# Queries and keys in channel order, stacked through HBM, in an attention block on one core

## The edit

q and k are projected with channels on the partitions and tokens along the free axis: per batch four products of 128 channels by 256 tokens for each of the two banks' halves (even channels of the pairs to be rotated in one half, odd ones in the other, by a permuted weight), 24 matmuls of 256 columns in place of 12 of 512 and two bias matmuls of 512. The biases are added in the rotation, which becomes eight VectorE operations of 256 columns in place of four of 512. The sum is split into an upper part (one ScalarE cast a bank) and a lower part (one GpSimd subtraction a bank) in `hl`. `put_half` writes these to an HBM buffer `stacked`, six stores of 256 KB a batch; `stack_in` reads them into the stacks, eight loads of 192 KB a batch and eight of 8 KB for the constant and mask rows. The 32 transposes and the 8 ScalarE copies are gone.

Stages are dealt out anew: the RMS norm runs four batches ahead, the pipeline begins one iteration earlier, two of the eight maxima of a batch (`AHEAD = 2`) are taken in its own iteration, and the output projection lags by two batches, so that the last two fall into the feed-forward. VectorE gives up five kinds of operation: the upper part of `hT`, the masked copy of v, the maxima's rows and the upper part of `onT` go to ScalarE, the product with the inverse sums to GpSimd. The row sums are read back from HBM in one load. In the setup the weights are split in nine strided pieces each on ScalarE and GpSimd, and the rotation tables and bias columns are turned by TensorE. The diff, cut to its core (the lists of the other engines' iterations are left out):

```diff
         hT = sb("hT", [P, 2, 2, KD, SEQ], F32R)
-        rot = sb("rot", [P, NT, 2, 2 * D])
...
+            def put_half(n, par, hn, c, a):
+                if live(n):
+                    wait(sp, (hi_ready, lo_ready)[a], 2 * n + c + 1)
+                    for u in range(2):
+                        wait(sp, stk_in[par][u], 96 * hn)
+                    for slot in (((0, 1), (2,)), ((1, 2), (0,)))[c][a]:
+                        sp.dma_start(stacked[par, c, slot].rearrange("e p n -> p e n"),
+                                     hl[:, par, a, c, :].rearrange("p (e n) -> p e n", e=2).bitcast(F32)).then_inc(half_put[c], 16)
+            def stack_in(n, par, hn, u):
+                if live(n):
+                    wait(sp, s2_done, 8 * (n - 2) + 4 * (u + 1))
+                    for c in range(2):
+                        wait(sp, half_put[c], 48 * (n + 1))
+                    done = stk_in[par][u]
+                    for j in range(2):
+                        for c in range(2):
+                            rows = stacked[par, c].rearrange("s e p n -> (s e) (p n)")
+                            g = 2 * j + u
+                            sp.dma_start((qst, kst)[c][STK * j + HD:STK * (j + 1), par, 4 * u:4 * u + 4, :].bitcast(F32),
+                                         rows[:, g * 32 * SEQ:(g + 1) * 32 * SEQ]).then_inc(done, 16)
+                    for row, stk, first_row in ((NB, qst, 0), (n, kst, 1)):
+                        src = mrows[bass.ds(row, 1), :].rearrange("(a b) n -> a b n", a=1)
+                        sp.dma_start(stk[first_row:P:STK, par, 4 * u:4 * u + 4, :].bitcast(F32),
+                                     src.to_broadcast([2, 4, SEQ])).then_inc(done, 16)
...
             def iteration(b, par, hb):
-                put_mixed(b - 1, 1 - par, 1)
+                f, s, odd = b + 2, b + 1, 1 - par
+                stack_in(s, odd, hb + par, 1)
                 if live(b):
...
-                get_mixed(b - 1, 1 - par, 1)
...
-                put_rsum(b - 1, 1 - par)
-                get_rsum(b - 1, 1 - par)
-                if live(b + 1):
+                put_mixed(b - 1, odd, 1)
+                if live(b) and live(b + 6):
+                    wait(sp, x_loaded[par], (hb + 3) * 16)
+                    load_x(b + 6, par)
+                get_mixed(b - 1, odd)
+                put_half(f, par, hb + 1, 0, 0)
+                put_half(f, par, hb + 1, 1, 0)
+                put_half(f, par, hb + 1, 0, 1)
+                put_rsum(b - 1, odd)
+                if live(s):
                     wait(sp, mrow_ready, 2 * b + 3)
-                    maxima_to_stacks(1 - par, 0)
+                    maxima_to_stacks(odd, 0)
+                put_half(f, par, hb + 1, 1, 1)
                 put_mixed(b, par, 0)
-                get_mixed(b, par, 0)
+                get_rsum(b - 1, odd)
+                stack_in(f, par, hb + 1, 0)
             pipeline(sp, iteration)
             put_mixed(NB - 1, 1, 1)
-            get_mixed(NB - 1, 1, 1)
+            get_mixed(NB - 1, 1)
...
+            def scale_mixed(n):
+                if live(n):
+                    wait(pool, mix_in, 32 * (n + 1))
+                    wait(pool, rsum_in, 32 * (n + 1))
+                    wait(pool, ont_ready, n)
+                    g.tensor_tensor(onf[:], on[:], rbc[:], ALU.mult).then_inc(on_f, 1)
...
+                def add(c):
+                    if live(f):
+                        wait(pool, rotated, 2 * f + c + 1)
+                        wait(pool, hi_ready, 2 * (f - 1) + c + 1)
+                        g.tensor_tensor(qk[:, c, :], rot[:, c, 0, :], rot[:, c, 1, :], ALU.add).then_inc(summed, 1)
+                def lower(c):
+                    if live(f):
+                        wait(pool, hi_ready, 2 * f + c + 1)
+                        g.tensor_tensor(hl[:, par, 1, c, :], qk[:, c, :], hl[:, par, 0, c, :].bitcast(F32), ALU.subtract).then_inc(lo_ready, 1)
...
-            def stack(n, par, u, w):
-                if live(n):
-                    t, keys = w // 2, w % 2
-                    src = bank((U_STK0, U_STK1)[u][w])[:].rearrange("p (i n) -> p i n", i=4)
-                    wait(act, tq_done[u], 4 * n + w + 1)
-                    wait(act, s2_done, 8 * (n - 2) + 4 * (u + 1))
-                    nc.scalar.copy((qst, kst)[keys][:, par, 4 * u:4 * u + 4, t * P:(t + 1) * P], src).then_inc(stk_ready[u], 1)
-            def hi(f, t):
+            def hi(f, par, c):
                 if live(f):
-                    wait(act, summed, 2 * f + t + 1)
-                    wait(act, tq_done[1], 4 * (f - 1) + 2 * t + 2)
-                    slots = tok[:, t].rearrange("p a h (s e) -> p a h s e", e=HD)
...
+            def maxima_row(n, u):
+                if live(n):
+                    wait(act, mt_done, 2 * n + u + 1)
+                    wait(act, max_in[u], 16 * n)
+                    nc.scalar.copy(mrow[32 * u:32 * u + 8, :], bank((U_MT0, U_MT1)[u])[32 * u:32 * u + 8, 0:SEQ]).then_inc(mrow_ready, 1)
+            def on_upper(n):
+                if live(n):
+                    wait(act, on_f, n + 1)
+                    wait(act, wo_done, n)
+                    nc.scalar.copy(onT[:, 0], onf[:]).then_inc(on_hi, 1)
...
-            def rotate(f, t):
+            def rotate(f, c, e):
                 if live(f):
-                    src = bank(U_QK[t])[:].rearrange("p (h e) -> p h e", e=HD)
-                    swap = bank(U_QK[t])[:].rearrange("p (h i two) -> p h i two", i=HD // 2, two=2)[:, :, :, ::-1]
-                    wait(dve, qk_done, 2 * f + t + 1)
-                    wait(dve, summed, 2 * (f - 1) + t + 1)
-                    v.tensor_tensor(rot[:, t, 0, :].rearrange("p (h e) -> p h e", e=HD), src,
-                                    rope_sb[:, 0, t:t + 1, :].to_broadcast([P, 2 * NH, HD]), ALU.mult)
-                    v.tensor_tensor(rot[:, t, 1, :].rearrange("p (h i two) -> p h i two", i=HD // 2, two=2), swap,
-                                    rope_sb[:, 1, t:t + 1, :].rearrange("p o (i two) -> p o i two", two=2)
-                                    .to_broadcast([P, 2 * NH, HD // 2, 2]), ALU.mult).then_inc(rotated, 1)
+                    src = bank(U_QK[c])[:, e * SEQ:(e + 1) * SEQ]
+                    col = bcol[:, 2 * c + e:2 * c + e + 1]
+                    if e == 0:
+                        wait(dve, qk_done, 2 * f + c + 1)
+                        wait(dve, summed, 2 * (f - 1) + c + 1)
+                    v.scalar_tensor_tensor(out=rot[:, c, 0, e * SEQ:(e + 1) * SEQ], in0=src, scalar=col, in1=turn[:, 0],
+                                           op0=ALU.add, op1=ALU.mult)
+                    a = v.scalar_tensor_tensor(out=rot[:, c, 1, (1 - e) * SEQ:(2 - e) * SEQ], in0=src, scalar=col, in1=turn[:, 1 + e],
...
-            def stack(b, n, u, w):
-                if live(n):
-                    t, keys, k = w // 2, w % 2, (U_STK0, U_STK1)[u][w]
-                    if u == 0 and keys == 0:
-                        wait(pe, tok_ready, 2 * n + t + 1)
-                    bank_free(pe, b, k)
-                    src = tok[:, t, keys].rearrange("p (i j) s -> p i (j s)", j=2).bitcast(F32)
-                    for i in range(4):
-                        a = nc.tensor.transpose(bank(k)[:, i * P:(i + 1) * P], src[:, 4 * u + i, :], ident[:])
-                    a.then_inc(tq_done[u], 1)
             def maxima_t(b, n, u):
...
-            def project_qk(b, f, par, t):
+            def project_qk(b, f, par, c):
...
-                    bank_free(pe, b, U_QK[t])
...
-                    for k in range(KD):
-                        mm3(bank(U_QK[t])[:], [hT[:, par, a, k, t * P:(t + 1) * P] for a in (0, 1)],
-                            [wqkv[:, a, k, 0:2 * D] for a in (0, 1)], k == 0, False)
-                    mm(bank(U_QK[t])[:], ones_r[:], brow_r[:, R_QK:R_QK + 2 * D], False, True).then_inc(qk_done, 1)
+                    bank_free(pe, b, U_QK[c])
+                    for e in range(2):
+                        for k in range(KD):
+                            a = mm3(bank(U_QK[c])[:, e * SEQ:(e + 1) * SEQ],
+                                    [wqkv[:, a, k, (2 * c + e) * P:(2 * c + e + 1) * P] for a in (0, 1)],
+                                    [hT[:, par, a, k, :] for a in (0, 1)], k == 0, k == KD - 1)
+                    a.then_inc(qk_done, 1)
             def project_v(b, s, par):
...
             def iteration(b, par, hb):
-                f, s, l, odd = b + 2, b + 1, b + 3, 1 - par
+                f, s, l, m, odd = b + 2, b + 1, b + 3, b + 4, 1 - par
                 def attend(p):
                     scores(b, par, p)
-                    scores_for_max(s, odd, p)
-                    if p == 0:
+                    if p < AHEAD:
+                        scores_for_max(b, par, hb, p + 8 - AHEAD)
+                    else:
+                        scores_for_max(s, odd, hb + par, p - AHEAD)
+                    if p == 1:
                         mix(b - 1, odd, 3)
```

(160 more changed lines are left out.)

388 lines of the change are left out of this document (165 added, 223 removed).

## The computation

```python
def _rmsnorm(x, weight):
    inv = jax.lax.rsqrt(jnp.mean(x * x, axis=-1, keepdims=True) + EPS_RMS)
    return x * inv * weight
...
cq = _activation_quant(c)
wq = _weight_quant(w_proj)
emb = jnp.einsum('btc,dc->btd', cq, wq) + b_proj
scale, shift = jnp.split(emb, 2, axis=-1)
xn = _rmsnorm(x, rms_weight)
return xn * (1.0 + scale) + shift
...
def _apply_rotary(x, sin, cos):
    xe, xo = (x[..., ::2], x[..., 1::2])
    re = xe * cos - xo * sin
    ro = xo * cos + xe * sin
    return jnp.stack((re, ro), axis=-1).reshape(x.shape)
...
residual = x
h = _ada_norm(x, cond, ln1_g, ln1_b, ada1_w, ada1_b)
q = _split_heads(h @ wq + bq)
k = _split_heads(h @ wk + bk)
v = _split_heads(h @ wv + bv)
sin, cos = _rotary_sin_cos(x.shape[1])
q = _apply_rotary(q, sin, cos)
k = _apply_rotary(k, sin, cos)
scores = jnp.einsum('bhqd,bhkd->bhqk', q, k) / np.sqrt(HD).astype(np.float32)
scores = jnp.where(attn_mask[:, None, None, :], scores, -jnp.inf)
attn = jax.nn.softmax(scores, axis=-1)
out = jnp.einsum('bhqk,bhkd->bhqd', attn, v)
out = out.transpose(0, 2, 1, 3).reshape(x.shape[0], x.shape[1], H)
x = residual + out @ wo + bo
residual = x
h = _ada_norm(x, cond, ln2_g, ln2_b, ada2_w, ada2_b)
ff = jax.nn.gelu(h @ ff_w1 + ff_b1, approximate=False) @ ff_w2 + ff_b2
return residual + ff
```

## Baseline

| | before |
|---|---|
| median of 3 runs | 642.64 us (640.84 to 642.71) |
| the profiled execution's own time | 641.92 us |
| its span in the trace | 640.1 us |
| TensorE busy | 568.4 us (89%) |
| VectorE busy | 438.2 us (68%) |
| ScalarE busy | 355.2 us (55%) |
| GpSimd busy | 349.6 us (55%) |
| mean granted TensorE clock | 0.983 |

### Profiler output for the unedited kernel

How to read it: one execution, slowest core, us unless ns; L and a number is a source line. 1 busy time by engine, 2 the same in 40 slices (tenths; PEclk the granted TensorE clock), 3 DMA queues, 4 the chain that set the end, 5 groups by cost and what they waited for, 6 DMA issues and landing times.

```text
span 640.1 us, 14365 instructions
## 1 busy us (share of the span) xinstructions
PE 568.4 (89%) x4957; PEld 461.6 (72%) x4957; DVE 438.2 (68%) x761; ACT 355.2 (55%) x649; POOL 349.6 (55%) x434
## 2 busy tenths in 40 slices
PE   4467699989989989989988998869799999999997
PEld 4155467666666666666666766637799999999997
DVE  6648788788788788778779886663455555454541
ACT  5243477677677677677676676556133333334331
POOL 2265655455465465365356454043677777767773
PEclk9989799999999999999999999989899999999999
DMA  8200012112111112112112011112000000000000
GB/s 275 105 2 1 8 38 78 52 58 67 50 60 61 50 59 66 46 59 68 43 59 68 29 60 52 45 53 69 18 25 26 18 33 16 16 33 16 16 34 34
DMA packets 34884, 31.42 MB, mean 49 GB/s; under 512 B 7266, under 2 KB 33522, under 8 KB 34852
## 3 DMA queue, kind: packets, MB, share of 16 engines
q1 hardware_dynamic: 34852, 30.99, 15.1%
HBM read 17.61 MB, written 12.85 MB: 48 GB/s over the span
## 4 chain that ended last, share of the span: by engine, by line
PE 48%; issue 19%; POOL 16%; DVE 9%; DMA 3%; ACT 2%; SPq 1%; DVEq 0%; POOLq 0%; ACTq 0%
PE mb L965 22%; PE s L965 17%; PE po L965 4%; POOL onT L400 3%; POOL tok L465 3%; POOL tok L466 3%; PE mb L1044 3%; DVE nmax L772 2%; POOL qk L442 2%; POOL rstd L477 1%; DVE xh L890 1%; DVE rot L789 1%; POOL X L429 1%; POOL var L474 1%; PE mb L1160 1%
## 5 line engine op out<-in xcount | busy, mean ns | idle before, releaser
L772 DVE TENSOR_REDUCE nmax<-s 128x4 f32<-128x1024 f32 x128 | 156.2, 1220 | 14.1 <-PE s L965 13.9
L549 ACT ACTIVATE prob<-s 128x1024 f32<-128x1024 f32 x128 | 132.4, 1034 | 48.4 <-PE s L965 48.1
L965 PE MATMUL s<-hT,tok 128*128 128x256 f32 x768 | 103.6, 285 | 0.0
L965 PEld LDWEIGHTS s<-hT,tok 128*128 128x128 f32 x768 | 96.2, 190 | 1.0 <-issue 0.8
L965 PE MATMUL mb<-w,qst 128*128 128x256 f32 x512 | 94.0, 281 | 2.0 <-POOL kst L514 2.0
L1044 PE MATMUL mb<-ident,tok 128*128 128x128 f32 x512 | 72.4, 286 | 11.8 <-POOL tok L467 10.8
L965 PEld LDWEIGHTS mb<-w,qst 128*128 128x128 f32 x512 | 78.9, 189 | 2.5 <-POOL kst L514 2.4
L965 PE MATMUL mb<-wqkv,hT 128*128 128x512 f32 (+1 forms) x384 | 79.9, 350 | 0.0
L1044 PEld LDWEIGHTS mb<-ident,tok 128*128 128x128 f32 x512 | 57.2, 145 | 30.8 <-issue 18.5
L442 POOL TENSOR_TENSOR qk<-rot 128x512 f32<-128x512 f32 x32 | 41.2, 1286 | 65.6 <-DVE rot L789 52.8
L965 PE MATMUL mb<-w,kst 128*128 128x256 f32 x256 | 71.6, 280 | 0.0
(11 more groups left out here) (137 smaller groups left out, 956.1 us busy)
## 6 DMA issues: line engine op xcount, KB each, us to landing
mixed<-oT SPq DMA_DIRECT2D x32, 256.0 KB, 2.1
X<-in_x SPq DMA_DIRECT2D x16, 256.0 KB, 2.9
on<-mixed SPq DMA_DIRECT2D x32, 128.0 KB
rbc<-rsums SPq DMA_DIRECT2D x32, 128.0 KB
out<-rot SPq DMA_DIRECT2D x16, 256.0 KB, 2.1
prob<-in_ada SPq DMA_DIRECT2D x2, 512.0 KB, 5.5
oT<-in_w SPq DMA_DIRECT2D x1, 1024.0 KB, 9.2
w_raw<-in_w SPq DMA_DIRECT2D x1, 1024.0 KB, 7.3
```

The source lines that it names most:

```text
L549: nc.scalar.activation(prob[:, (p // 2) % 2, 2 * (p % 2):2 * (p % 2) + 2].rearrange("p j t n -> p (j t n)"), s2[:].rearrange("p j t n -> p ...
L772: v.tensor_reduce(dst[:, 8 * u:8 * u + 2, :, i:i + 1], s1[:], AX.X, ALU.max, negate=True).then_inc(maxed, 1)
L965: return nc.tensor.matmul(o, lhs, rhs, start=start, stop=stop, skip_group_check=True)
```

## Forecast, written ahead of the run

The prediction took TensorE to set the attention loop's pace, VectorE close behind. From 642.6 us it took off 55 (3.7 a batch over some 15 batches) and added about 10 for the start, giving 598 us, range 570 to 632.

## On the chip

New time over old: 1.103, so slower.

The changed kernel takes 708.9 us against 642.7 us before: ratio 1.103, 95% interval 1.099 to 1.107. It is 66 us slower.

The account below looks back on a forecast made before the run.

Parts of the forecast that it names:

- What the engines save: Attention loop: TensorE falls from 21.7 and VectorE from 19.5 to about 17.3 us; a batch from 23.5 to 19.8, saving 55.
- the handing back and forth: Attention loop: TensorE and VectorE, level and alternating on each pair of heads, take about 19.8 us a batch, not 17.3.
- The price of a rotation of 256 columns: VectorE in the loop: about 0.48 us each, estimated from the v copies; eight cost about 1.1 more than four of 512.
- What is added ahead of the loop: Before the first scores: one more pipeline iteration, longer setup, two serial transfers of about 2.9 us each; about 10 us.
- It fits: Queue in the loop: 3.1 MB a batch beside about 1.3, at about 320 GB/s, takes about 14 us of each 20.
- The other side: Loop: stacks or rows of maxima, queued behind the stores, come late; period 24.5 us, time near 668; slower 0.13.

## Looking back

### Why the prediction was wrong

The forecast was 598 us, 570 to 632, with the change faster at 0.84. Measured were 708.9 us.

The main cause: the round trip of the stacks through HBM costs 114 us, more than twice what the change saves elsewhere. With the six stores and the stack loads of each batch, and the waits on them, left out from the third batch on, the kernel took 595.2 us, 47 less than the 642.6 before.

**What the engines save: right, in part by luck.** The forecast took 4.4 us of transposes a batch from TensorE and about 2 us net from VectorE, and expected 19.8 us a batch where the two hand work back and forth. Without the round trip a batch took 19.7 us, from first to last exponential, with TensorE 93% busy. VectorE's work came to 17.3 us a batch, as forecast, but TensorE's to 18.3 where the forecast had 17.3 (93% and 88% of 19.7); the 2.5 us that it added for the handing back and forth, without a row, took that up. The price of a rotation of 256 columns, estimated as 0.48 us, measured 0.475.

**What is added ahead of the loop: nearly right.** The forecast gave 10 us for the longer start and nothing for the tail. The first exponential came at 78.3 us in place of 72.1, and from the last one to the end it took 3 us more.

**"It fits": the step that failed.** The forecast divided the added 3.1 MB and the old 1.3 MB a batch by about 320 GB/s, got 14 of 20 us, and so gave the traffic no price in the loop; it costs 114 us. Without it the sum holds: 598 against 595.2. Two things in this step were wrong.

- The rate. 320 GB/s is what the old queue moved for a full share of 16 engines. The new loads moved about 144 GB/s at a DMA share of 0.38, about 6 of 16 engines; in the stretch with the stores it was 294. At these two rates the traffic of a batch takes about 21 us (an estimate: 1.6 MB of loads at 144 GB/s, 2.8 MB of the rest at 294), more than the forecast's batch of 19.8 and still not the 26.9 that were measured. The Trainium skill, page "DMA: Bandwidth & Descriptors", section "Why a DMA increments its semaphore by 16 and not by 1", says that a transfer is spread over the largest number of engines up to 16 that divides the slowest dimension of both its sides. The traces agree in the share: 0.38 for sources of 6 rows, 0.47 for 8, 0.99 for 48. With 8 groups of rows in place of 6 rows, at the same bytes and issues, the kernel took 684.9 us, 24 less. With 48 rows and twice as many stores it took 721.9: the loads still moved only 193 GB/s, and the issues of the stores grew by 4.7 us a batch.
- The question itself. Whether transfers fit into a batch is a question of throughput, and the DMA engines were busy only 51% of the time between 200 and 300 us, with 0.06 to 0.09 in the two microseconds in which a projection is rotated. What counted was latency on a ring. In every batch the scores wait for stacks (16 waits, 87.8 us of TensorE's time), behind them on TensorE stands the projection from which the next stacks are made, and its split, store and load follow in one queue that is issued in program order. That ring took 25.8 us in the batch that was followed, 9.3 of them from the first issue of six loads to the landing of the last. With all issues and waits kept and the bytes cut to a sixteenth the kernel took 633.1 us. So about 76 us go with bytes, which make transfers land late, and about 38 us with issues, program order and the fixed time to landing.

**The other side was named, but priced too low.** The forecast's sentence for slower had the stacks or the rows of maxima queued late in every iteration, at 24.5 us a batch and 668 us. That is what happened, though behind the loads more than the stores, at 26.9 us and 708.9; slower had a chance of 0.13. The rows showed that all would go through one queue; the sum did not follow one batch's transfers through it.

**No single wait is the cause.** With nobody waiting for the stacks but all their traffic kept, the kernel took 719.2 us: TensorE waited 30 us in 100 for rows of maxima, 8 KB that were issued behind the loads and landed 6 us later. With both projections, all rotations and the stores moved ahead, it took 723.1 us. What the runs tell apart is the round trip as a whole, and in it bytes from issues; that a ring through the one queue sets the pace is read from the traces, as neither run that was to open it made the kernel faster. Whether a second queue for the small transfers would give the time back was not tried.

**Nor is TensorE's clock.** The granted clock between 200 and 300 us fell from 1.00 to 0.90, and after a wait of over 5 us a group of 12 matmuls took 2.86 us in place of 1.67. With 32 idle transposes a batch put into that wait it was 0.97, and the kernel took 704.0 us; its ratio to the kernel before, 1.092 to 1.105, overlaps the changed kernel's, 1.099 to 1.107. The same run shows how little TensorE's work was worth here: as many transposes as the change had removed could be put back into the wait with no loss that shows.

### What to carry to other kernels

Before work is moved from an engine to a trip through HBM, follow one batch's data around its ring: the issue of each transfer, the landing of the last, and what stands behind it in program order; if the ring is longer than the batch, neither idle engines nor bandwidth to spare help. Price a transfer by its own shape, as the rows of its slowest dimension can leave most DMA engines idle (6 rows ran at a share of 0.38 here), and expect small transfers issued behind large ones in one queue to land late (8 KB after 6 us here). To see what such a trip costs, leave it out in one run and keep its issues with few bytes in another; taking away one wait can just let the next one show.

### What the runs showed of the hardware

- Loads from 6 source rows of 32 KB moved 144 GB/s at a DMA share of 0.38, from 48 rows of 4 KB 193 GB/s at 0.99, both into 48 partitions; while stores from 128 partitions ran, 342 GB/s were moved at 0.97 (262 to 263 us of the changed kernel). A high share did not mean a high rate.
- Issuing a 192 KB load took the queue's engine about 0.7 us from 6 source rows, also with a sixteenth of the bytes, and 0.31 to 0.43 us from 48; a load of 8 KB of constant rows took 0.57, a 256 KB store 0.41 in the median and a 128 KB store, into the buffer laid out for 48 rows, 0.60. Twelve loads a batch are some 8 us of issue alone.
- An 8 KB transfer behind the stack loads landed 6.0 us after its issue began; with the loads cut to a sixteenth, another landed after 1.65 us.
